# A Mamba-2 block on one core: another order of the 18 projected tiles of a step

## The chip, the core and the metric

The kernel runs on one core of one Trainium2 chip. The metric is the device time of one execution in microseconds. The engines are TensorE (PE; its weight loads are listed as PEld), VectorE (DVE), ScalarE (ACT), GpSimd (POOL) and SyncE (SP), which issues the DMAs. Each engine works through its own instructions in program order, and semaphores hold one engine back until another has done its part.

## The reference

Two residual layers on a tensor of 2 x 512 tokens x 512 channels. The first is the long one:

```python
x = x + _L0_attn_ref(_layernorm(x), ...)      # Mamba-2: in-projection, convolution, scan, gate, norm, out-projection
x = x + _L0_ffn_ref(_layernorm(x), ...)       # one 512 x 512 product with a sign matrix
# inside the first:
proj = hidden_states @ in_proj_w.T            # 512 -> gate 8192 | xBC 10240 | dt 128
xBC = silu(conv(xBC))                         # causal, 4 taps, one filter per channel
x, Bm, Cm = split(xBC)                        # x 8192, B and C 8 groups x 128 each
y = _ssd(x, Bm, Cm, D, dt, dt_bias)           # chunked scan, 128 heads of 64, chunks of 128 tokens
yg = y * silu(gate)
out = (yg * rsqrt(mean(yg**2 per group) + eps)) * norm_w
return out @ out_proj_w.T
```

Everything is float32. Each projection and out-projection product is made of three passes over operands split into a rounded high part and a remainder (`whi`, `wlo`, `hThi`, `hTlo`).

## The kernel before

The work goes in 16 steps: 2 batches x 8 groups of heads. A step of one group covers 512 tokens x 1024 channels of x and is cut into 8 slots (0 to 7): four chunks of 128 tokens, each in two halves of 8 heads. While the slots of a step scan that step's group, they project the next step's: 18 tiles of 128 channels x 512 tokens, 12 matmuls each. Eight tiles are gates (g), eight are x, one is B and one is C. `SLOT_TILES` says which tiles stand in which slot; every engine derives its order from it. All projected tiles go through a ring of three PSUM banks (`proj_ps`), and the weights through rings of three in SBUF (`wraw`, `whi`, `wlo`), so tile j can start only when tile j-3 has left its bank.

What a tile passes through: SP loads `wraw`; ACT copies it rounded to `whi` (`split_w`, L624); POOL makes `wlo = wraw - whi` (L781); PE runs 12 matmuls (L409). Then a gate leaves on ACT alone (L657), either as a plain copy or, from slot 6 on, through Silu; the gates that were copied (`RAW_GATES`, three of them) get one Silu together at the end of slot 7 (L674). A tile of x, B or C leaves on ACT with scale and bias of tap 0 (L651), and DVE adds three taps, reading the same PSUM bank (`convolve`, L1006), which is free only then. In slot 6 ACT runs Silu over the first half of x, the second half of x (L666, 128x2048 each) and B with C (L668).

In a slot PE does: the first projected tile; `prepare` for the next slot (x turned around, L508, and at even next slots B and the scores, L514 and L515); the other tiles; `scan` (L532, L537, and L545 for the state); at even slots `sum_squares` of the slot before (L495); and `out_project` of the slot before (L409 into `out_ps`). `prepare` waits for the Silu of the step's x, B and C. `sum_squares` waits for POOL's sum (L848), which follows from ACT's squares (L682), which follow in ACT's order the eight Exp of `decays` (L701) and `chunk_decays` (L689, L692); L692 waits for a small sum on DVE (L1063).

In slots 0 and 1 ACT and DVE also split the step's 8 tiles of the out-projection's weights, four in each slot: ACT L714, DVE L1052 (`split_o`), two before the slot's convolution and two behind it. The raw weights come through a ring of two buffers (`oraw`).

At the change of batch (slot 0 of step 7) PE puts its two projected tiles at the end of the slot, because the other batch's input has to be loaded first (`input_late`). The last step projects nothing.

Of the kernel before, what the change touches and what calls it, by code (L numbers as in the profile page):

```python
# [18 lines left out]
ACT = mybir.ActivationFunctionType  # L19

P = 128
B, T, H = 2, 512, 512
# [4 lines left out]
XT = GC // P  # L27
U = T // P
HH = HPG // 2
HT = XT // 2  # L30
HC = HH * HD
SLOTS = 2 * U
STEPS = B * G
NSLOT = STEPS * SLOTS
TAPS = 4
CONV = XT + 2
PT = CONV + XT

SLOT_TILES = ("xg", "xg", "xx", "xx", "xx", "BCg", "ggg", "gg")
TILES = "".join(SLOT_TILES)  # L40
FIRST_TILE = [len("".join(SLOT_TILES[:k])) for k in range(SLOTS + 1)]
IS_CONV = [t != "g" for t in TILES]
KIND_INDEX = [sum(c == IS_CONV[j] for c in IS_CONV[:j]) for j in range(PT)]
X_SILU_SLOT = 6

RAW_GATES = TILES[:FIRST_TILE[X_SILU_SLOT]].count("g")
LAST_FREE = STEPS % 2
# [9 lines left out]
def build(nc, x_d, w_d, wdt_d, par_d, dtb_d, ow_d, sign_d, scale_d, const_d, out_d):  # L57
    ctx = ExitStack()
    with ctx:
# [76 lines left out]
        def fn_tokens(f):  # L136
# [26 lines left out]
        tap0, taps, gate_up, x_silu, gate_silu = (sem("tap0"), sem("taps"), sem("gate_up"),  # L163
                                                   sem("x_silu"), sem("gate_silu"))
# [107 lines left out]
        def last_tap(step, c):  # L272

            return (TAPS - 1) * (CONV * step + c + 1)
# [126 lines left out]
        def _(pe):  # L401
# [95 lines left out]
            def prepare(sl):  # L497
                hf, u, p = sl.k % 2, sl.k // 2, sl.par
                tok = slice(u * P, (u + 1) * P)
                pe.wait_ge(x_silu, 3 * sl.s + 3)  # L500
                if sl.q0 == 0:
                    pe.wait_ge(dt_up, B)
                if sl.q0 > 0:
                    pe.wait_ge(xdt_up, sl.n())
                    if hf == 0:
                        pe.wait_ge(ms_up, START + sl.s * U + u - 1)
                for j in range(HT):
                    last = pe.transpose(xT_ps[:, j * P:(j + 1) * P], xs[p][:, hf * HT + j, tok], ident)  # L508
                last.then_inc(x_tr, 1)
                if hf == 0:  # L510
                    if sl.q0 > 0:
                        pe.wait_ge(seg_up, sl.n())
                        pe.wait_ge(btok_up, sl.s * U + u)
                    pe.transpose(btok_ps, bc[p][:, 0, tok], ident)  # L514
                    pe.matmul(scores_ps, bc[p][:, 0, tok], bc[p][:, 1, tok], start=True, stop=True).then_inc(scores_mm, 1)  # L515
# [78 lines left out]
        def _(act):  # L594
# [36 lines left out]

            def leave_projection(sl, j):
                p, c = 1 - sl.par, KIND_INDEX[j]
                act.wait_ge(proj_mm, PT * (sl.s + 1) + j + 1)
                if sl.q0 == 0:
                    act.wait_ge(dt_tr, B)
                if sl.q0 == 1:
                    act.wait_ge(dt_st, 16 * 2 * U * B)
                    act.wait_ge(cs_st, 16 * B)
                if IS_CONV[j]:  # L640

                    if c == 0:
                        act.wait_ge(par_ld[p], par_loads(sl, 1))
                        if sl.q0 >= 0:

                            act.wait_ge(y_lo, START + sl.s * SLOTS)
                            act.wait_ge(y_sq, START + sl.s * SLOTS)
                    if c == XT and sl.q0 >= 0:
                        act.wait_ge(scores_mm, START + U * sl.s)
                        act.wait_ge(cdec_up, START + READ * sl.s)  # L650
                    act.activation(conv_tile(p, c), proj_ps[j % RING][:], ACT.Identity,  # L651
                                   bias=par[p][:, PAR_B + c:PAR_B + c + 1],
                                   scale=par[p][:, c * TAPS + TAPS - 1:c * TAPS + TAPS]).then_inc(tap0, 1)
                else:
                    if c == 0 and sl.q0 >= 0:
                        act.wait_ge(y_gated, START + sl.s * SLOTS)
                    act.activation(gate[p][:, c], proj_ps[j % RING][:],  # L657
                                   ACT.Copy if c < RAW_GATES else ACT.Silu).then_inc(gate_up, 1)

            def silu_x(sl):  # L660

                p = 1 - sl.par
                for h in range(2):
                    act.wait_ge(taps, last_tap(sl.s + 1, (h + 1) * HT - 1))
                    v = xs[p][:, h * HT:(h + 1) * HT]
                    act.activation(v, v, ACT.Silu).then_inc(x_silu, 1)  # L666
                act.wait_ge(taps, last_tap(sl.s + 1, CONV - 1))
                act.activation(bc[p][:], bc[p][:], ACT.Silu).then_inc(x_silu, 1)  # L668

            def silu_gate(sl):  # L670
                p = 1 - sl.par
# [22 lines left out]
            def decays(sl):  # L694
                r = sl.k % 2
                ncs = dt_of(sl, 1)
                act.wait_ge(seg_masked, sl.n() + 1)
                act.wait_ge(dtcs_ld[sl.par], par_loads(sl, 0))
                for h in range(HH):

                    last = act.activation(seg[:, r, h], seg[:, r, h], ACT.Exp, bias=ncs[:, h:h + 1])  # L701
                last.then_inc(seg_exp, 1)
# [29 lines left out]
            def slot(sl):  # L732
                now, then = sl.tiles(), sl.at(1).tiles() if sl.q0 < NSLOT else range(0)
                w_first = 2 if sl.q0 in W_FIRST else 0
                split_w(sl.at(1), then[:w_first])
                if sl.q0 == -SLOTS:
                    norm_input(1)
                decays_first = 0 < sl.k < SLOTS - 1
                if sl.next and decays_first:
                    chunk_decays(sl.at(1))  # L740
                    decays(sl.at(1))
                if sl.prev:
                    gated(sl.at(-1))
                if sl.next and not decays_first:
                    chunk_decays(sl.at(1))
                feed_forward(sl, None, turn, None)
                if sl.cur and sl.q0 >= SLOTS and sl.k < 2:
                    split_o(sl, range(sl.k * HT, sl.k * HT + 2))
                early = min(1, len(now)) if sl.k < X_SILU_SLOT and sl.next and sl.q0 >= 0 else 0
                if early:  # L750
                    leave_projection(sl, now[0])
                if sl.next and not decays_first:
                    decays(sl.at(1))
                for i in range(RING):
                    for j in now[max(i, early):i + 1]:
                        leave_projection(sl, j)
                    split_w(sl.at(1), then[max(i, w_first):i + 1])
                    if i == 1 and sl.proj and sl.k == X_SILU_SLOT:
                        silu_x(sl)
                if sl.cur and sl.q0 >= SLOTS and sl.k < 2:  # L760
                    split_o(sl, range(sl.k * HT + 2, (sl.k + 1) * HT))
                if sl.proj and sl.k == SLOTS - 1:
                    silu_gate(sl)
                split_o(Slot(0), FIRST_O_SPLIT.get(sl.q0, ()))
                if sl.q0 == LAST + 2:
                    split_sign()
                first_stages(sl, {"turn": input_hi, "soft": soft_part})
# [111 lines left out]
        def _(dve):  # L879
# [115 lines left out]
            def convolve(sl, tiles):  # L995

                p = 1 - sl.par
                for j in tiles:
                    c = KIND_INDEX[j]
                    for tap in range(1, TAPS if IS_CONV[j] else 1):  # L1000
                        if tap == 1:
                            dve.wait_ge(tap0, CONV * (sl.s + 1) + c + 1)
                        else:
                            dve.wait_ge(taps, last_tap(sl.s + 1, c - 1) + tap - 1)
                        v = conv_tile(p, c)[:, tap:T]
                        dve.scalar_tensor_tensor(out=v, in0=proj_ps[j % RING][:, 0:T - tap],  # L1006
                                                 scalar=par[p][:, c * TAPS + TAPS - 1 - tap:c * TAPS + TAPS - tap],
                                                 in1=v, op0=ALU.mult, op1=ALU.add).then_inc(taps, 1)
# [101 lines left out]
                                         op1=ALU.add).then_inc(acc_up, 1)  # L1110

            def slot(sl):
                conv = sl.tiles() if sl.k < X_SILU_SLOT else range(0)
                if sl.next and leaves(sl.at(1)):
                    end_decay(sl.at(1))
                if sl.prev:
# [75 lines left out]
```

## Time and profile before

| | |
|---|---|
| median of 3 runs | 1675.24 us (1673.08 to 1677.93) |
| the profiled execution's own time | 1673.64 us, its span 1671.9 us |
| busy share of the span | PE 97%, DVE 82%, ACT 70%, POOL 62% |
| chain that ended last, by engine | PE 67%, DVE 13%, ACT 11%, issue 5%, POOL 2% |
| one undisturbed step | 98.1 us (from one Silu of B and C to the next) |
| first and last Silu of B and C | 80.1 and 1557.1 us |

The busy share of PE is the union of its matmuls, whose ends are modelled; where PE really stood still, the list of instructions in order of time names the idle time and what ended it in square brackets. The page's shares average over three kinds of stretches: a start of about 100 us, in which layer norm and the step sizes are computed beside the first group's projection; 15 steps with projection; and a last step with the feed-forward layer. What the order of tiles can change is read inside a step.

### The profile page before, as it was taken

How to read it: one execution, taken by the hardware profiler on the slowest of the kernel's cores; microseconds unless marked ns; L12 is line 12 of the kernel's file. 1: busy time of each engine (PE TensorE's matmuls, PEld its weight loads, DVE VectorE, ACT ScalarE, POOL GpSimd, SP SyncE). 2: the span in 40 equal slices, each digit the busy share in tenths (PEclk: the TensorE clock that was granted, in tenths of full speed). 3: DMA queues.
4: the chain of work that ended last, by engine and by line, in shares of the span. 5: the costliest groups of instructions: out<-in, count | busy, mean ns of one | idle time of the engine just before them, and what ended most of it. 6: DMA issues, size and time to landing. Idle time of an engine off the chain costs nothing.

```text
span 1671.9 us, 28685 instructions
## 1 busy us (share of the span) xinstructions
PE 1615.2 (97%) x9812; PEld 1284.8 (77%) x9812; DVE 1378.9 (82%) x1973; ACT 1174.4 (70%) x2339; POOL 1040.2 (62%) x1039
## 2 busy tenths in 40 slices
PE   6989999999999999998999999999999999999888
PEld 5768778787787878787787877878778787877676
DVE  6789696978969698894978969697896969889696
ACT  4676867678686776866677686767868677686752
POOL 2366675766667576674766667576676757667452
PEclk9999999999999999999999999999999999999999
DMA  3842333433333233333433333243333324343221
GB/s 119 212 133 89 118 119 98 137 106 114 114 110 124 94 130 106 127 114 122 133 104 124 104 117 120 96 140 104 114 114 110 123 95 131 101 131 108 76 102 38
DMA packets 104718, 191.08 MB, mean 114 GB/s; under 512 B 28544, under 2 KB 31744, under 8 KB 104064
## 3 DMA queue, kind: packets, MB, share of 16 engines
q1 hardware_dynamic: 104576, 189.26, 34.9%
q8 instruction: 80, 1.31, 0.3%
q14 instruction: 62, 0.51, 0.1%
HBM read 183.45 MB, written 5.77 MB: 113 GB/s over the span
## 4 chain that ended last, share of the span: by engine, by line
PE 67%; DVE 13%; ACT 11%; issue 5%; POOL 2%; DMA 1%; SPq 1%; DVEq 0%; ACTq 0%; POOLq 0%
PE proj_ps L409 33%; PE out_ps L409 17%; PE y_ps L532 5%; DVE olo L1052 5%; PE y_ps L537 4%; ACT seg L701 4%; PE st_ps L545 3%; PE xT_ps L508 2%; ACT ohi L714 1%; DVE xs L1006 1%; PE xT_ps L495 1%; ACT ysq L682 1%; ACT whi L624 1%; DVE cdec L1081 1%; ACT L692 1%
## 5 line engine op out<-in xcount | busy, mean ns | idle before, releaser
L781 POOL TENSOR_TENSOR wlo<-wraw,whi 128x512 fp32r<-128x512 f32 x288 | 368.0, 1295 | 213.0 <-ACT whi L624 213.0
L409 PE MATMUL proj_ps<-hThi,whi 128*128 128x512 f32 x1152 | 464.0, 403 | 10.9 <-POOL wlo L781 5.3
L409 PE MATMUL proj_ps<-hThi,wlo 128*128 128x512 f32 x1152 | 451.5, 392 | 0.0
L409 PE MATMUL proj_ps<-hTlo,whi 128*128 128x512 f32 x1152 | 450.1, 391 | 0.0
L701 ACT ACTIVATE seg<-seg,dtcs 128x128 f32<-128x128 f32 x1024 | 312.5, 388 | 90.6 <-POOL seg L813 90.6
L841 POOL TENSOR_TENSOR sq<-ysq 128x256 f32<-128x256 f32 x128 | 115.4, 901 | 324.3 <-ACT ysq L682 324.3
L1006 DVE SCALAR_TENSOR_TENSOR xs<-proj_ps,par,xs 128x511 f32<-128x511 f32 (+2 forms) x384 | 286.2, 746 | 25.8 <-ACT xs L651 16.7
L409 PEld LDWEIGHTS proj_ps<-hThi,whi 128*128 128x128 f32 x1152 | 217.5, 189 | 55.0 <-issue 7.2
L409 PEld LDWEIGHTS proj_ps<-hThi,wlo 128*128 128x128 f32 x1152 | 217.0, 188 | 47.4
L409 PEld LDWEIGHTS proj_ps<-hTlo,whi 128*128 128x128 f32 x1152 | 217.7, 189 | 42.9 <-issue 0.9
L409 PE MATMUL out_ps<-ohi,yhi 128*128 128x512 f32 x512 | 228.1, 446 | 0.4 <-DVE acc L1109 0.4
L409 PE MATMUL out_ps<-ohi,ylo 128*128 128x512 f32 x512 | 202.0, 395 | 0.0
L409 PE MATMUL out_ps<-olo,yhi 128*128 128x512 f32 x512 | 201.0, 393 | 0.0
L532 PE MATMUL y_ps<-seg,xdt 128*64 128x128 f32 x2048 | 190.4, 281 | 0.0
L624 ACT ACTIVATE whi<-wraw 128x512 fp32r<-128x512 f32 x288 | 177.2, 622 | 8.6 <-DMA wraw<-in_w 7.1
L1095 DVE TENSOR_TENSOR seg<-seg,misc_ps 128x1024 f32<-128x1024 f32 x128 | 155.2, 1212 | 19.3 <-ACT seg L701 19.3
L822 POOL TENSOR_TENSOR xs<-xs,par 128x512 f32<-128x512 f32 x128 | 146.6, 1145 | 39.2 <-issue 33.6
L1052 DVE SCALAR_TENSOR_TENSOR olo<-oraw,par,ohi 128x512 fp32r<-128x512 f32 x128 | 135.4, 1095 | 31.1 <-ACT ohi L714 29.7
L532 PEld LDWEIGHTS y_ps<-seg,xdt 128*64 128x64 f32 x2048 | 120.3, 138 | 43.5 <-issue 43.3
L537 PE MATMUL y_ps<-cdec,state 128*64 128x128 f32 x1536 | 149.7, 274 | 0.0
L813 POOL TENSOR_SCALAR_AFFINE_SELECT seg<-csb 128x1024 f32<-128x1024 f32 x128 | 147.6, 1153 | 0.0
L692 ACT ACTIVATE dend<-dend 128x8 f32<-128x8 f32 x96 | 20.1, 209 | 171.5 <-DVE dend L1063 171.1
(149 smaller groups left out, 2826.7 us busy)
## 6 DMA issues: line engine op xcount, KB each, us to landing
wraw<-in_w SPq DMA_DIRECT2D x288, 256.0 KB, 2.9
csb<-cs_scratch SPq DMA_DIRECT2D x128, 512.0 KB, 4.2
oraw<-in_ow SPq DMA_DIRECT2D x128, 256.0 KB, 2.7
out<-acc SPq DMA_DIRECT2D x8, 256.0 KB, 2.0
acc<-in_x SPq DMA_DIRECT2D x4, 256.0 KB, 3.7
acc<-in_x SPq DMA_DIRECT2D x1, 1024.0 KB, 7.8
hT_scratch<-ohi SPq DMA_DIRECT2D x1, 1024.0 KB, 5.0
hT_scratch<-olo SPq DMA_DIRECT2D x1, 1024.0 KB, 7.3
```

Source lines behind the costliest of these rows:

```text
L409: last = pe.matmul(out, a(kt), m(kt), start=start and kt == 0 and i == 0, stop=stop and kt == n_k - 1 and i == 2)
L532: last = pe.matmul(y_ps[i * HD:(i + 1) * HD, cols], xdt[:, r, h * HD:(h + 1) * HD], seg[:, r, h], start=True, stop=not reads(sl))
L537: last = pe.matmul(y_ps[i * HD:(i + 1) * HD, cols], state[:, hf, h * HD:(h + 1) * HD], cdec[:, r, h], start=False, stop=True)
L624: act.activation(whi[:, j % RING], wraw[:, j % RING], ACT.Copy).then_inc(w_hi, 1)
L701: last = act.activation(seg[:, r, h], seg[:, r, h], ACT.Exp, bias=ncs[:, h:h + 1])
L781: pool.tensor_tensor(wlo[:, j % RING], wraw[:, j % RING], whi[:, j % RING].bitcast(F32), ALU.subtract).then_inc(w_lo, 1)
L813: pool.affine_select(out=seg[:, r], in_=csb[:, r], compare_op=ALU.is_ge, fill=masked, base=0, pattern=[[0, HH], [1, P]], channel_multiplie ...
L822: pool.tensor_tensor(v, v, d.unsqueeze(2).to_broadcast([P, HT, P]), ALU.mult).then_inc(dx_up, 1)
L841: pool.tensor_tensor(sq2[:], ysq[:, 0:2], ysq[:, 2:4], ALU.add).then_inc(sq_part, 1)
L1006: dve.scalar_tensor_tensor(out=v, in0=proj_ps[j % RING][:, 0:T - tap], scalar=par[p][:, c * TAPS + TAPS - 1 - tap:c * TAPS + TAPS - tap], ...
L1052: dve.scalar_tensor_tensor(out=olo[:, c], in0=oraw[:, c % 2], scalar=par[sl.par][:, PAR_N + c:PAR_N + c + 1], in1=ohi[:, c].bitcast(F32), ...
L1095: dve.tensor_tensor(seg[:, r], seg[:, r], scores_ps.unsqueeze(1).to_broadcast([P, HH, P]), ALU.mult).then_inc(seg_up, 1)
```

## The change

The order of the 18 tiles over the slots becomes "gg gg xx xx xx BCg xxg gg" instead of "xg xg xx xx xx BCg ggg gg". So no tile with a convolution stands in slots 0 and 1; the last two tiles of x stand in slot 6. The Silu of x is parted: the first half of x and B with C still in slot 6, the second half in slot 7, ahead of that slot's two gates. Five gates instead of three are copied raw, and their common Silu moves from the end of slot 7 to the end of slot 6. `prepare` of slot 0 waits for two of the three Silu, that of the other slots for all. The weights are laid out in the new order by the host; their number and size stay.

```diff
-SLOT_TILES = ("xg", "xg", "xx", "xx", "xx", "BCg", "ggg", "gg")
+SLOT_TILES = ("gg", "gg", "xx", "xx", "xx", "BCg", "xxg", "gg")
...
-                pe.wait_ge(x_silu, 3 * sl.s + 3)
+                pe.wait_ge(x_silu, 3 * sl.s + (2 if sl.k == 0 else 3))
...
-            def silu_x(sl):
+            def silu_low_x(sl):
...
-                for h in range(2):
-                    act.wait_ge(taps, last_tap(sl.s + 1, (h + 1) * HT - 1))
-                    v = xs[p][:, h * HT:(h + 1) * HT]
-                    act.activation(v, v, ACT.Silu).then_inc(x_silu, 1)
+                act.wait_ge(taps, last_tap(sl.s + 1, LAST_LOW_X))
+                v = xs[p][:, 0:HT]
+                act.activation(v, v, ACT.Silu).then_inc(x_silu, 1)
+                act.wait_ge(taps, last_tap(sl.s + 1, LAST_BC))
+                act.activation(bc[p][:], bc[p][:], ACT.Silu).then_inc(x_silu, 1)
+
+            def silu_high_x(sl):
+                v = xs[1 - sl.par][:, HT:XT]
                 act.wait_ge(taps, last_tap(sl.s + 1, CONV - 1))
-                act.activation(bc[p][:], bc[p][:], ACT.Silu).then_inc(x_silu, 1)
+                act.activation(v, v, ACT.Silu).then_inc(x_silu, 1)
...
+                if sl.proj and sl.k == SLOTS - 1:
+                    silu_high_x(sl)
                 for i in range(RING):
...
                     if i == 1 and sl.proj and sl.k == X_SILU_SLOT:
-                        silu_x(sl)
+                        silu_low_x(sl)
...
-                if sl.proj and sl.k == SLOTS - 1:
+                if sl.proj and sl.k == X_SILU_SLOT:
                     silu_gate(sl)
```

What ACT does from slot 6 into slot 0 of the next step, before. The rows begin behind the squares of slot 6; `xs` L666 is the Silu of x, `gate` L674 the common Silu of the gates, `whi` the rounding of the weights of the tile that PE projects next.

```order
L657 ACT_TABLE_LOAD
L657 ACTIVATE gate<-proj_ps 128x512
L624 ACTIVATE whi<-wraw 128x512
L657 ACTIVATE gate<-proj_ps 128x512
L624 ACTIVATE whi<-wraw 128x512
L666 ACTIVATE xs<-xs 128x2048 x2
L668 ACTIVATE bc<-bc 128x1024
L657 ACTIVATE gate<-proj_ps 128x512
...
L657 ACT_TABLE_LOAD
L657 ACTIVATE gate<-proj_ps 128x512
L624 ACTIVATE whi<-wraw 128x512
```

The same place of the changed kernel, whose lines are numbered anew (L657 is now the leaving of x, L663 that of a gate, L628 the rounding of weights, L671 and L678 the two Silu of x, L684 that of the gates):

```order
L657 ACTIVATE xs<-proj_ps,par 128x512
L628 ACTIVATE whi<-wraw 128x512
L671 ACT_TABLE_LOAD
L671 ACTIVATE xs<-xs 128x2048
L673 ACTIVATE bc<-bc 128x1024
L663 ACTIVATE gate<-proj_ps 128x512
L684 ACTIVATE gate<-gate 128x2560
...
L678 ACT_TABLE_LOAD
L678 ACTIVATE xs<-xs 128x2048
L663 ACTIVATE gate<-proj_ps 128x512
L628 ACTIVATE whi<-wraw 128x512
```

The table load of slot 6 now stands behind the second tile, one Silu of half of x has gone from slot 6 to slot 7, and there it stands ahead of the first `whi` of the next slot 0. The gates' Silu stands in slot 6.

What DVE does in the second half of slot 1 and on into slot 2, before (`olo` L1052 is `split_o`, `xs` L1006 the convolution, `seg` the scores, `dend` L1063 the first instruction of slot 2):

```order
L1052 SCALAR_TENSOR_TENSOR olo<-oraw,par,ohi 128x512 x2
L1071 TENSOR_TENSOR xdt<-xT_ps,dtcs 128x512
L1089 COPY btok<-misc_ps 128x128
L1006 SCALAR_TENSOR_TENSOR xs<-proj_ps,par,xs 128x511
L1006 SCALAR_TENSOR_TENSOR xs<-proj_ps,par,xs 128x510
L1006 SCALAR_TENSOR_TENSOR xs<-proj_ps,par,xs 128x509
L1095 TENSOR_TENSOR seg<-seg,misc_ps 128x1024
L1052 SCALAR_TENSOR_TENSOR olo<-oraw,par,ohi 128x512 x2
L1063 TENSOR_TENSOR dend<-csb,dtcs 128x8
```

And in the changed kernel:

```order
L1065 SCALAR_TENSOR_TENSOR olo<-oraw,par,ohi 128x512 x2
L1084 TENSOR_TENSOR xdt<-xT_ps,dtcs 128x512
L1102 COPY btok<-misc_ps 128x128
L1108 TENSOR_TENSOR seg<-seg,misc_ps 128x1024
L1065 SCALAR_TENSOR_TENSOR olo<-oraw,par,ohi 128x512 x2
L1076 TENSOR_TENSOR dend<-csb,dtcs 128x8
```

The three taps are gone from here, and in the same way from slot 0; they stand in slot 6 now.

## Rows read from the trace of the kernel before

**Rows 1.** The page, part 1: busy time, share of the span, instructions.

```profile
PE 1615.2 (97%) x9812; PEld 1284.8 (77%) x9812; DVE 1378.9 (82%) x1973; ACT 1174.4 (70%) x2339; POOL 1040.2 (62%) x1039
```

**Rows 2.** Stretch of 100 us: length, each engine's busy us, granted clock, DMA share, GB/s.

```profile
250.00:350.00 100.00, 99.40 (x611) 79.19 (x610) 84.66 (x119) 73.73 (x149) 64.97 (x65) 1.00 0.35 112
```

**Rows 3.** Who waited for whom: us in total, times, longest.

```profile
DVE ms L1102 <- PE xT_ps L495: 90.9, 16, 6.0
...
PE xT_ps L495 <- POOL sqs L848: 8.5, 14, 0.7
```

**Rows 4.** PE in time, slots 0 and 2: start, us, instruction [idle before].

```profile
678.65 0.39 PE L409 MATMUL proj_ps<-hThi,whi 128*128 128x512 f32 x1
...
686.63 0.38 PE L495 MATMUL xT_ps<-const,sqs 128*128 128x128 f32 x2
...
710.35 0.49 PE L495 MATMUL xT_ps<-const,sqs 128*128 128x128 f32 x2 [0.60 <-POOL sqs L848]
```

**Rows 5.** POOL in time, slot 2.

```profile
708.50 0.73 POOL L841 TENSOR_TENSOR sq<-ysq 128x256 f32<-128x256 f32 x1 [4.39 <-ACT ysq L682]
...
709.84 0.46 POOL L848 TENSOR_TENSOR sqs<-sqs,sq 128x128 f32<-128x128 f32 x1
```

**Rows 6.** ACT in time, slots 1 and 2.

```profile
699.90 0.73 ACT L714 ACTIVATE ohi<-oraw,par 128x512 fp32r<-128x512 f32 x1 [0.94 <-DMA oraw<-in_ow]
701.39 0.73 ACT L714 ACTIVATE ohi<-oraw,par 128x512 fp32r<-128x512 f32 x1 [0.76 <-DMA oraw<-in_ow]
...
704.76 0.21 ACT L692 ACTIVATE dend<-dend 128x8 f32<-128x8 f32 x1 [1.70 <-DVE dend L1063]
704.88 2.44 ACT L701 ACTIVATE seg<-seg,dtcs 128x128 f32<-128x128 f32 x8
```

**Rows 7.** DVE in time, slots 0 and 1.

```profile
684.45 2.30 DVE L1006 SCALAR_TENSOR_TENSOR xs<-proj_ps,par,xs 128x511 f32<-128x511 f32 x3
...
698.85 2.30 DVE L1006 SCALAR_TENSOR_TENSOR xs<-proj_ps,par,xs 128x511 f32<-128x511 f32 x3
...
702.19 2.46 DVE L1052 SCALAR_TENSOR_TENSOR olo<-oraw,par,ohi 128x512 fp32r<-128x512 f32 x2
```

**Rows 8.** ACT in time, slots 6 and 7.

```profile
659.94 0.60 ACT L657 ACTIVATE gate<-proj_ps 128x512 f32<-128x512 f32 x1 [1.16 <-PE proj_ps L409]
...
660.95 3.70 ACT L666 ACTIVATE xs<-xs 128x2048 f32<-128x2048 f32 x2
...
665.50 0.58 ACT L657 ACTIVATE gate<-proj_ps 128x512 f32<-128x512 f32 x1
667.80 0.63 ACT L680 ACTIVATE yhi<-xs 128x512 fp32r<-128x512 f32 x1 [1.71 <-PE out_ps L409]
...
672.83 1.28 ACT L657 ACT_TABLE_LOAD   x1
...
674.62 0.62 ACT L624 ACTIVATE whi<-wraw 128x512 fp32r<-128x512 f32 x1
```

**Rows 9.** Groups of ACT, shapes apart: count | busy us, mean ns | idle before.

```profile
L651 ACT ACTIVATE xs<-proj_ps,par 128x512 f32<-128x512 f32 x128 | 98.0, 766 | 23.5 <-PE proj_ps L409 23.0
...
L674 ACT ACTIVATE gate<-gate 128x1536 f32<-128x1536 f32 x16 | 23.8, 1487 | 0.0
```

**Rows 10.** POOL in time, slots 7 and 0.

```profile
675.32 2.54 POOL L781 TENSOR_TENSOR wlo<-wraw,whi 128x512 fp32r<-128x512 f32 x2 [4.94 <-ACT whi L624]
...
683.46 0.79 POOL L848 TENSOR_TENSOR sqs<-sqs,sq 128x128 f32<-128x128 f32 x1
```

**Rows 11.** PE in time, the start.

```profile
29.29 0.47 PE L409 MATMUL proj_ps<-hThi,whi 128*128 128x512 f32 x1 [2.37 <-DVE xs L1006]
...
98.39 2.08 PE L545 MATMUL st_ps<-xdtd,btok 128*128 128x512 f32 x2 [4.01 <-POOL xdtd L830]
```

**Rows 12.** PE in time, slot 0 of step 7, the change of batch.

```profile
779.97 1.12 PE L545 MATMUL st_ps<-xdtd,btok 128*128 128x512 f32 x2 [1.58 <-POOL xdtd L830]
782.76 0.77 PE L495 MATMUL xT_ps<-const,sqs 128*128 128x128 f32 x2 [1.66 <-DVE xdt L1071]
```

More of the change, by code:

```diff
@@ L44 @@
 X_SILU_SLOT = 6
+CONVS = [t for t in TILES if t != "g"]
+CONV_TILE = [{"x": CONVS[:n].count("x"), "B": XT, "C": XT + 1}[t] for n, t in enumerate(CONVS)]
+LAST_LOW_X, LAST_BC = CONV_TILE.index(HT - 1), CONV_TILE.index(XT + 1)
 RAW_GATES = TILES[:FIRST_TILE[X_SILU_SLOT]].count("g")
@@ L633, in leave_projection @@
                 p, c = 1 - sl.par, KIND_INDEX[j]
+                if IS_CONV[j]:
+                    c = CONV_TILE[c]
                 act.wait_ge(proj_mm, PT * (sl.s + 1) + j + 1)
                 if sl.q0 == 0:
-                    act.wait_ge(dt_tr, B)
+                    act.wait_ge(cs_mm, B)
                 if sl.q0 == 1:
@@ L748, in slot @@
                     split_o(sl, range(sl.k * HT, sl.k * HT + 2))
-                early = min(1, len(now)) if sl.k < X_SILU_SLOT and sl.next and sl.q0 >= 0 else 0
+                early = min(1, len(now)) if sl.k <= X_SILU_SLOT and sl.next and sl.q0 >= 0 else 0
                 if early:
@@ L998, in convolve @@
                 for j in tiles:
-                    c = KIND_INDEX[j]
-                    for tap in range(1, TAPS if IS_CONV[j] else 1):
+                    n = KIND_INDEX[j]
+                    c = CONV_TILE[n]
+                    for tap in range(1, TAPS):
                         if tap == 1:
-                            dve.wait_ge(tap0, CONV * (sl.s + 1) + c + 1)
+                            dve.wait_ge(tap0, CONV * (sl.s + 1) + n + 1)
                         else:
-                            dve.wait_ge(taps, last_tap(sl.s + 1, c - 1) + tap - 1)
+                            dve.wait_ge(taps, last_tap(sl.s + 1, n - 1) + tap - 1)
                         v = conv_tile(p, c)[:, tap:T]
@@ L1112, in slot @@
             def slot(sl):
-                conv = sl.tiles() if sl.k < X_SILU_SLOT else range(0)
+                conv = [j for j in sl.tiles() if IS_CONV[j]]
                 if sl.next and leaves(sl.at(1)):
@@ L1167 @@
     convs = by_group(w[inter:2 * inter], w[2 * inter:2 * inter + G], w[2 * inter + G:2 * inter + 2 * G])
-    w_g = np.stack([(convs if IS_CONV[j] else gates)[:, KIND_INDEX[j]] for j in range(PT)], axis=1)
+    w_g = np.stack([convs[:, CONV_TILE[KIND_INDEX[j]]] if IS_CONV[j] else gates[:, KIND_INDEX[j]]
+                    for j in range(PT)], axis=1)
     cw = f(L0_attn_conv_w).reshape(-1, P, TAPS)
```

## The prediction

> **What bounds the kernel now.** I read the page's busy shares first: PE is busy for 97% of the span [rows 1]. A stretch in the middle shows more: PE 99.40 of 100 us at full clock, DVE 85, ACT 74, POOL 65 [rows 2]. There the other engines matter only where they make PE wait, so the next view is the list of who waited for whom. For PE inside the steps it has one entry that repeats: `sum_squares` (L495) on POOL's sum, 8.5 us in 14 waits [rows 3], one of about 0.60 us per step, in slot 2 [rows 4]. A step takes 98.1 us; without this wait PE would need 97.5. So inside the steps at most 8.5 us are to be had, about 0.5%. The rest of PE's idle time lies at the start, at the change of batch and in the last step.
>
> Following the wait back in order of time: POOL's sum ends at 710.30; its first part started at 708.50 behind ACT's squares, for which POOL had stood idle for 4.39 us [rows 5]. ACT came to the squares late because its eight Exp (2.44 us) started at 704.88, behind a small Exp that had waited 1.70 us for DVE's `dend` [rows 6]. DVE came to `dend` at 704.6, when its last two `split_o` of slot 1 ended (702.19 + 2.46) [rows 7]. In slots 0 and 1 DVE carries four `split_o` and a convolution each.
>
> **The change part by part.**
>
> *Slots 0 and 1 lose a convolution each.* That is 2.30 us of DVE at 684.45 and 2.30 at 698.85 [rows 7]. Not all of it arrives at `dend`. In slot 0, the `split_o` behind the convolution need ACT's `ohi`, so the slot's end hardly moves. In slot 1 the last two need `ohi` that ended at 700.63 and 702.12, both behind a DMA [rows 6]. So DVE's first of them can start at about 700.6 and its second at 702.1, instead of 702.19 for the pair; at half of 2.46 us each the pair ends at 703.3 and not at 704.65. I take 1.3 us. The bounds are 0, if the DMA comes later, and 2.3, if it comes earlier as well. The whole chain, `dend`, Exp, squares, sum, moves by that much, since ACT waits at 704.76 and POOL at 708.50 for nothing else. 1.3 is more than 0.60: the wait goes in all its 14 places, **-8.5 us**. What is late next there is PE itself, with 0.7 us to spare.
>
> *Slot 6 gains two convolutions* of 2.3 us each. They lie in DVE's idle time: in slot 6 DVE waits 6.0 us for PE's `sum_squares`, 90.9 us over 16 steps [rows 3], against 4.6 of new work. PE needs the two banks only in slot 7, behind `scan` and `out_project` of slot 6. I cost them at nothing; without that cover each would cost PE up to 2.3 us a step.
>
> *ACT in slot 6.* The two leaving tiles are x instead of g: 0.77 for 0.60 us [rows 8, 9]. The table load moves from ahead of the first tile, where the wait for PE's second tile (1.16 us, [rows 8]) hid most of it, to behind the second tile: 1.30 us on ACT's own path, at the 1.28 of the load's row. One of two Silu of half of x goes: 3.70 / 2 = 1.85. The leaving of the third tile, which ended at 666.08 [rows 8], then ends about 0.2 earlier, at 665.9. Behind it comes the gates' Silu, now of five tiles: 1.487 for three [rows 9], and by the step from there to 3.70 / 2 for four about 0.4 a tile, so 2.3 us. ACT is through at 668.0 or 668.1, where it now starts slot 7 at 667.80, on a wait for PE [rows 8]. Slot 7 starts 0.2 us late.
>
> *ACT in slot 7.* The Silu of the second half of x, 1.85 us, stands between the table load at 672.83 and the first `whi` of the next slot 0, which started at 674.62 [rows 8]. With the 0.2 that `whi` is 2.05 us later. POOL waits for just this (4.94 us idle) and makes `wlo` in 2.54 / 2 = 1.27 us from 675.32 [rows 10]: ready at 676.6 before, at 678.65 after. PE's first matmul that needs it starts at 678.65 [rows 4], with its weight load 0.2 earlier. So the change uses up all the spare time of this place: a **new wait of about 0.15 us** (0.05 to 0.25). It comes in the 13 steps whose slot 0 projects in the usual way and has a step before it: 2.0 us. Behind it on POOL stand the two `wlo`, `skip`, `mask`, `decayed` and the sum for `sum_squares` of slot 0, which ended at 684.25 [rows 10] against PE's need at 686.63 [rows 4]: 2.4 us to spare, 2.05 used. **+2.0 us**, with 0 and 8 as the bounds: 0 if the Silu starts earlier than I have it, 8 if POOL also loses 0.4 to 0.5 us to DVE (first rival).
>
> POOL's instructions are stretched where DVE works beside them: the same L848 takes 0.79 us in slot 0 and 0.46 in slot 2 [rows 5, 10]. The Trainium skill ("SBUF — State Buffer", section "SBUF: two separate sides") says that DVE and GpSimd share one pair of ports as an exclusive lock, so that the later instruction waits for the whole of the earlier one. The rows agree in kind. By that rule a `wlo` that meets one of DVE's instructions would be late by the rest of it, and the sum would be nearer to the first rival's; by the `wlo` rows, 1.27 us also beside DVE, it stays at 2.0.
>
> *The start.* The first tile is a gate now, so PE's fourth tile need not wait for the first one's convolution: 2.37 us [rows 11]. Whether this lead lives until the stretch ends is decided at PE's wait of 4.01 us for POOL's `decayed` [rows 11], which hangs on ACT by way of `whi` and the Exp. ACT carries two more x tiles of 0.17 each shortly ahead of it, so I take 2.37 - 0.3, **-2.1 us**. The bounds are 0, all of it swallowed by the Silu of x in slot -1, and -4.0, the whole wait.
>
> *The change of batch.* Here PE comes early to `scan` and `sum_squares`, which wait for POOL, 1.58 and 1.66 us [rows 12]. The 2.05 us of ACT in slot 7 go straight through POOL to the first of these; DVE's missing convolution and the shorter leaving of a gate give 0.2 to 0.4 back: **+1.6 us**, bounds 0 and +4.
>
> *The end.* The last step projects nothing, so there is no convolution to move in it and no `whi` behind the moved Silu: 0, within 1 us.
>
> **Sum.** -8.5 + 2.0 - 2.1 + 1.6 = -7.0 us. The profiled execution took 1673.64 us, its span 1671.9; 1673.64 - 7.0 = 1666.6. It stands 1.6 us below the median of the runs, so the time to be measured is 1675.24 - 7.0 = **1668.2 us**.
>
> **The rivals.**
>
> *The new place takes what the old one gives.* At slot 0 of each step there are two tight spots behind one another on POOL, one 0.15 us short, one 0.35 to spare. If POOL's chain is stretched there as L848 is (0.79 - 0.46 = 0.33 us for one short instruction, [rows 5, 10]), PE waits about 0.6 a step: 13 x 0.6 = 7.8 for 2.0. -8.5 + 7.8 - 2.1 + 1.6 = -1.2, **1674 us**. For it: POOL and DVE meet there. Against it: the `wlo` rows keep to 1.27 us beside DVE.
>
> *The change doesn't do what it says.* DVE's last `split_o` may follow the DMA, not the convolution [rows 6]; if the two `ohi` come 1 us later, the wait in slot 2 stays. 0 + 2.0 - 2.1 + 1.6 = +1.5, **1676.7 us**. Against it: the loads are released by the first two `split_o` of slot 1, which move by nothing or earlier.
>
> *Slower: the switch to Silu costs more in its new place.* In slot 6 the table load stood under a wait; now it stands in ACT's chain to PE's weights, and slot 7's is followed by a long Silu. If a switch costs twice its row there, 1.28 us more, all of it arrives at `wlo`: 13 x (0.15 + 1.28) = 18.6, and 2.9 at the change of batch. -8.5 + 18.6 - 2.1 + 2.9 = +10.9, **1686 us**. It decides as soon as ACT's `whi` is 2.6 us late instead of 2.05. Against it: from the load at 672.83 to the `whi` at 674.62 there are 1.79 us, and the load's 1.28 with a gate of 0.6 fill them.
> The Trainium skill ("ScalarE: Activation LUTs", section "What ACT_TABLE_LOAD costs") puts a switch at 1283 ns for the load and some 1380 ns for a drain. The row agrees with the load; of a drain behind it, it shows nothing.
>
> *Nothing new at slot 0 and nothing lost at the change of batch:* -8.5 - 2.1 = -10.6, **1664.6 us**.
>
> **How the numbers follow.** Forecast 0.50 (its own range 1664 to 1672), the new wait takes the gain 0.22, the old wait stays 0.13, slower by the switch 0.10, nothing new 0.05. The range takes in the first three and the last and reaches into the slower one: 1661 to 1680. A measurement of this kernel tells about 0.3%, 5.0 us, from no change. Faster by more: most of the forecast, the last case and a little of the first rival, 0.53. Within: the rest of the forecast and nearly all of the first two rivals, 0.35. Slower: 0.12.
>
> **What the profile after would show.** Right: no wait of L495 on POOL in slot 2; DVE's `dend` of slot 2 about 1.3 us earlier against PE; `whi` of slot 0's first tile about 2 us later, a wait of PE for `wlo` at slot 0 of 0.05 to 0.25 us; DVE's two convolutions in slot 6 done before `sum_squares` there; a step of 97.7 us. Wrong: a step of 98.1 or more; the slot-2 wait still there; a wait of PE on `taps` in slot 7 or on the Silu of x at `prepare` of slot 1; a start or a change of batch that moves by more than 4 us.

## The result and the profile after

The changed kernel takes 1667.22 us (median of 6 runs, 1666.15 to 1668.19) against 1674.61 for the kernel before (6 runs on the same chip, 1672.22 to 1677.93): a ratio of 0.9953, 95% interval 0.9941 to 0.9966. The forecast was 1668.2. The profiled execution took 1667.44 us, its span 1665.7.

The page's busy shares stay within a point of [rows 1]; the same stretch of 100 us as in [rows 2] no longer shows any idle PE:

```profile
PE 1621.8 (97%) x9812; PEld 1286.1 (77%) x9812; DVE 1379.3 (83%) x1973; ACT 1188.3 (71%) x2339; POOL 1047.7 (63%) x1039
...
250.00:350.00 100.00, 100.00 (x611) 79.37 (x610) 85.35 (x121) 74.10 (x146) 67.53 (x67) 1.00 0.35 112
```

In the list of who waited for whom, the 14 waits for POOL's sum of [rows 3] are gone but for one of 0.5 us (`sum_squares` is L499 now). Two single waits are long instead, one in the start (L512 on the Silu of the second half of x) and one at the change of batch (L549 on `decayed`):

```profile
PE proj_ps L413 <- POOL wlo L793: 4.6, 3, 2.2
PE xT_ps L512 <- ACT xs L678: 3.7, 1, 3.7
PE st_ps L549 <- POOL xdtd L842: 3.7, 1, 3.7
...
PE xT_ps L499 <- POOL sqs L860: 0.5, 1, 0.5
```

Measured from one Silu of B and C to the next, an ordinary step went from 98.13 to 97.73 us. The two profiled executions, cut at the same events, against the prediction's terms:

| | predicted | measured |
|---|---|---|
| start, to the second Silu of B and C (173.9 to 170.9 us) | -2.1 | -3.0 |
| 13 ordinary steps | 13 x (-0.60 + 0.15) = -5.9 | -4.9 |
| the step with the change of batch (107.5 to 108.8) | -0.6 + 1.6 = +1.0 | +1.3 |
| from the last Silu of B and C to the end (114.8 to 115.1) | 0 | +0.3 |
| sum | -7.0 | -6.3 |

The list of waits hides a rest. In order of time around slot 2 (step 6), first the kernel before, then the changed one:

```profile
708.63 1.13 PE L545 MATMUL st_ps<-xdtd,btok 128*128 128x512 f32 x2
...
710.60 0.48 PE L409 MATMUL out_ps<-ohi,yhi 128*128 128x512 f32 x1
```

```profile
704.16 1.12 PE L549 MATMUL st_ps<-xdtd,btok 128*128 128x512 f32 x2
705.28 0.49 PE L499 MATMUL xT_ps<-const,sqs 128*128 128x128 f32 x2
705.53 0.48 PE L413 MATMUL out_ps<-ohi,yhi 128*128 128x512 f32 x1
```

From the state's matmul to `sum_squares` there are 1.72 us before (with the row at 710.35 of [rows 4]) and 1.12 after. In the slots where nothing is waited for the same two starts lie 0.96 apart, and `out_project` follows 0.14 later, not 0.25. So the wait cost 0.76 + 0.11 = 0.87 us a step before, not the 0.60 that the square bracket shows, and about 0.26 are left although no bracket shows them. The starts are measured; the ends are modelled.

The chain into it, from the changed kernel's DVE, POOL and ACT (slots 1 and 2; `decayed` is POOL's product that makes `xdtd`):

```profile
695.88 2.84 DVE L1065 SCALAR_TENSOR_TENSOR olo<-oraw,par,ohi 128x512 fp32r<-128x512 f32 x2 [0.69 <-ACT ohi L724]
698.65 1.00 DVE L1076 TENSOR_TENSOR dend<-csb,dtcs 128x8 f32<-128x8 f32 x1
...
698.16 1.47 POOL L842 TENSOR_TENSOR xdtd<-xdt,dend 128x512 f32<-128x512 f32 x1
...
699.69 0.21 ACT L702 ACTIVATE dend<-dend 128x8 f32<-128x8 f32 x1 [1.58 <-DVE dend L1076]
...
703.42 0.73 POOL L853 TENSOR_TENSOR sq<-ysq 128x256 f32<-128x256 f32 x1 [3.79 <-ACT ysq L692]
```

Against slot 6's `sum_squares` (664.45 us before, 659.78 after) DVE reached `dend` at 40.14 before and 38.87 after: 1.27 us earlier. But before it took 0.15 us and now 1.00, and ACT's Exp behind it came only 0.4 earlier (40.32 to 39.91), and so did the end of POOL's sum (45.85 to 45.45). `dend` ends 0.02 us after POOL's `decayed` (698.16 + 1.47). In the trace of the changed kernel, 17 of the 34 `dend` between 200 and 760 us took over 0.18 us, and each of the 17 ended 0.02 us after the end of a POOL instruction. In the trace before it was so for 11 of 34, in other slots: the sign was there to be read.

### The profile page after: what moved, and what is told of

It reads as the page before. It is cut to its first block, busy times and chain, and to the rows that moved or that the text cites. A ratio compares the mean times of both kernels' runs of the same rounds, so it can differ in the third digit from the quotient of the medians.

```text
span 1665.7 us, 28686 instructions
## 1 busy us (share of the span) xinstructions
PE 1621.8 (97%) x9812; PEld 1286.1 (77%) x9812; DVE 1379.3 (83%) x1973; ACT 1188.3 (71%) x2339; POOL 1047.7 (63%) x1039
## 4 chain that ended last, share of the span: by engine, by line
PE 89%; ACT 4%; DVE 3%; issue 2%; POOL 1%; DMA 1%; SPq 0%; DVEq 0%; ACTq 0%; POOLq 0%
PE proj_ps L413 45%; PE out_ps L413 20%; PE y_ps L536 7%; PE st_ps L549 5%; PE y_ps L541 5%; PE xT_ps L512 3%; PE xT_ps L499 1%; ACT seg L711 1%; DVE olo L1065 1%; PE misc_ps L519 1%; DMA oraw<-in_ow 1%; ACT ohi L724 0%; PE misc_ps L518 0%; ACT whi L628 0%; ACT L702 0%
## 5 line engine op out<-in xcount | busy, mean ns | idle before, releaser
L853 POOL TENSOR_TENSOR sq<-ysq 128x256 f32<-128x256 f32 x128 | 121.1, 946 | 316.7 <-ACT ysq L692 316.7
L1065 DVE SCALAR_TENSOR_TENSOR olo<-oraw,par,ohi 128x512 fp32r<-128x512 f32 x128 | 146.1, 1177 | 61.2 <-ACT ohi L724 61.2
L628 ACT ACTIVATE whi<-wraw 128x512 fp32r<-128x512 f32 x288 | 177.0, 621 | 10.5 <-DMA wraw<-in_w 6.6
L825 POOL TENSOR_SCALAR_AFFINE_SELECT seg<-csb 128x1024 f32<-128x1024 f32 x128 | 154.5, 1207 | 0.0
L1060 DVE TENSOR_TENSOR ylo<-xs,yhi 128x512 fp32r<-128x512 f32 x128 | 90.3, 705 | 62.4 <-ACT yhi L690 61.8
```

Source lines behind the costliest of these rows:

```text
L628: act.activation(whi[:, j % RING], wraw[:, j % RING], ACT.Copy).then_inc(w_hi, 1)
L825: pool.affine_select(out=seg[:, r], in_=csb[:, r], compare_op=ALU.is_ge, fill=masked, base=0, pattern=[[0, HH], [1, P]], channel_multiplie ...
L853: pool.tensor_tensor(sq2[:], ysq[:, 0:2], ysq[:, 2:4], ALU.add).then_inc(sq_part, 1)
L1065: dve.scalar_tensor_tensor(out=olo[:, c], in0=oraw[:, c % 2], scalar=par[sl.par][:, PAR_N + c:PAR_N + c + 1], in1=ohi[:, c].bitcast(F32), ...
```

## The experiments

Step and slot figures are from each run's trace; times of kernels run once are single runs. "Slot 2's wait" is the excess over 0.96 + 0.14 us as above.

**The Silu of the second half of x moved out of slot 0's way.** To the end of slot 6, and the gates' Silu to the end of slot 7.

```diff
-                if sl.proj and sl.k == SLOTS - 1:
-                    silu_high_x(sl)
...
                 if sl.proj and sl.k == X_SILU_SLOT:
+                    silu_high_x(sl)
+                if sl.proj and sl.k == SLOTS - 1:
                     silu_gate(sl)
```

> The changed kernel with the Silu of the second half of x at the end of slot 6 and the gates' Silu back at the end of slot 7; tile order as changed. Theory (ScalarE's chain to the weights makes the new wait at slot 0): the first whi of slot 0 comes about 2.0 us earlier against PE, the 0.21 us per step at slot 0 goes, a step takes 97.5 us instead of 97.73, and the change of batch loses about 1.6 us less; 13 x 0.21 + 1.6 = 4.3 us under the changed kernel, about 1663 us. Rival (POOL's instructions, stretched beside DVE, make it): the wait at slot 0 stays at 0.15 or more, a step at 97.7, the time within 2 us of the changed kernel's 1667.2.

Measured: 1667.06 us (4 runs), ratio 0.995 (0.9934 to 0.9967), as the change itself. Slot 0's wait is gone: from the last matmul of `out_project` to `prepare` it is 3.15 us in the changed kernel (673.75 to 676.90) and 2.95 here (676.10 to 679.05). The step stays at 97.73, because the 0.2 us came back in slot 2:

```profile
706.31 1.12 PE L549 MATMUL st_ps<-xdtd,btok 128*128 128x512 f32 x2
707.63 0.49 PE L499 MATMUL xT_ps<-const,sqs 128*128 128x128 f32 x2 [0.20 <-POOL sqs L860]
```

1.32 us between the two starts instead of 1.12. Slot 2's chain of DVE, ACT and POOL runs at its own pace through slots 0 and 1; when PE loses 0.2 us in slot 0, it waits 0.2 less in slot 2. The expected 97.5 fell. At the start and the change of batch this arrangement is no better: the second Silu of B and C comes at 173.3 instead of 170.9 us, the step with the change of batch takes 110.2.

**Only one of the two convolutions taken out.** Slot 1 free (slot 0 keeps one), then slot 0 free:

```diff
-SLOT_TILES = ("gg", "gg", "xx", "xx", "xx", "BCg", "xxg", "gg")
+SLOT_TILES = ("xg", "gg", "xx", "xx", "xx", "BCg", "xgg", "gg")
...
+SLOT_TILES = ("gg", "xg", "xx", "xx", "xx", "BCg", "xgg", "gg")
```

> One part alone: order xg gg xx xx xx BCg xgg gg, so only slot 1 is without a convolution and slot 0 keeps one. Theory (slot 1's convolution makes PE wait in slot 2; slot 0's lies behind ScalarE's ohi): the wait of L499 on POOL in slot 2 is gone as in the changed kernel (0.2 us or less left of 0.6), a step takes 97.5 to 97.7 us (slot 0's new wait shrinks as well, since the gates' Silu is a tile shorter and the table load is hidden again). Rival (DVE's whole load of slots 0 and 1 counts, each convolution about half): 0.3 us or more of the wait stay, a step 97.8 to 97.9.

> The other part alone: order gg xg xx xx xx BCg xgg gg, so only slot 0 is without a convolution and slot 1 keeps one. Theory (slot 1's convolution counts): the wait of L499 in slot 2 stays at 0.4 to 0.6 us, a step takes 97.9 to 98.1 us. Rival (each convolution counts half): 0.3 us stay, a step 97.7 to 97.8.

Measured: both steps 97.95 us; 1673.54 and 1668.93 us. With slot 1 free, DVE reaches `dend` at 39.10 instead of 40.14, but `dend` again takes 1.00, beside `decayed`. With slot 0 free it reaches it at 39.95, and it takes 0.15, since `decayed` has just ended (39.48). At the chain's end either gives about 0.2 us. The two times lie further apart than the steps: the step with the change of batch took 111.6 us in the first of these single runs and 109.0 in the second, and the stretch behind the last Silu of B and C 117.1 and 115.2.

**A known delay in slot 0.** The gates' Silu also put into slot 7, ahead of the Silu of x and of `whi`:

```diff
                 if sl.proj and sl.k == SLOTS - 1:
+                    silu_gate(sl)
                     silu_high_x(sl)
...
-                if sl.proj and sl.k == X_SILU_SLOT:
-                    silu_gate(sl)
```

> The changed kernel with the gates' common Silu (2.3 us) moved from the end of slot 6 to slot 7, ahead of the Silu of x and so ahead of the first whi of slot 0. Theory (no spare time is left between ScalarE's whi and PE at slot 0, each further microsecond passes on whole): whi is 2.1 us later, PE's wait at slot 0 grows from 0.2 to about 2.3 us, a step takes 99.8 us, 13 x 2.1 = 27 us more and 2 more at the change of batch, about 1696 us. Rival (there is still slack, as the weight load and POOL's order give some back): a step under 99.2, under 1688 us.

Measured: 1694.7 us; most steps 99.42. ACT's path to `wlo` carries straight through to PE:

```profile
584.93 2.52 POOL L792 TENSOR_TENSOR wlo<-wraw,whi 128x512 fp32r<-128x512 f32 x2 [8.97 <-ACT whi L628]
...
586.25 0.50 PE L413 MATMUL proj_ps<-hThi,whi 128*128 128x512 f32 x1 [1.86 <-POOL wlo L792]
```

From the last matmul of `out_project` to `prepare` it is 5.11 us here, against 2.95 in the first experiment, so slot 0 is 2.16 longer than without a wait; slot 2's wait is zero: 99.42 - 2.16 = 97.26. So once slot 0 has a wait larger than what slot 2 would lose, it alone counts.

**`dend` ahead of the last two `split_o`,** in the changed kernel:

```diff
-                if sl.next and leaves(sl.at(1)):
+                if sl.next and leaves(sl.at(1)) and not (sl.q0 >= SLOTS and sl.k == 2):
                     end_decay(sl.at(1))
...
+                if sl.cur and sl.q0 >= SLOTS and sl.k == 1:
+                    end_decay(sl.at(2))
                 if sl.cur and sl.q0 >= SLOTS and sl.k < 2:
                     split_o(sl, range(sl.k * HT + 2, (sl.k + 1) * HT))
```

> The changed kernel with one small instruction of DVE moved: `dend` of slot 2 is issued in slot 1 ahead of the last two `split_o`, where it stood behind them. Theory: what is left of slot 2's wait comes from the place of `dend`: it started 1.27 us earlier in the changed kernel but took 1.00 us instead of 0.15 beside POOL's `decayed`, so only 0.42 arrived. Moved ahead, it is done some 3 us before POOL's `decayed` begins, ACT's Exp no longer waits for it, POOL's sum is about 1 us earlier and slot 2 has no wait (about 0.16 us in the changed kernel). Step: PE's own 97.36 plus the 0.21 of slot 0's wait for `wlo` = 97.57 us, instead of 97.73. Rival: something else than `dend` holds ACT or POOL in slot 2; then the sum comes when it came and the step stays at 97.73.

Measured: 1659.17 us, step 97.47 us. Slot 2 has no wait left:

```profile
692.42 0.58 DVE L1076 TENSOR_TENSOR dend<-csb,dtcs 128x8 f32<-128x8 f32 x1
...
701.48 1.12 PE L549 MATMUL st_ps<-xdtd,btok 128*128 128x512 f32 x2
702.44 0.38 PE L499 MATMUL xT_ps<-const,sqs 128*128 128x128 f32 x2
702.58 0.47 PE L413 MATMUL out_ps<-ohi,yhi 128*128 128x512 f32 x1
```

0.96 and 0.14 us, and POOL's sum 1.09 us earlier. The 0.26 that went is more than the expected 0.16, by the 0.10 behind `sum_squares`; PE's own step is therefore 97.26, not 97.36. In its new place `dend` took 0.58 us and ended 0.02 behind POOL's `wlo` (691.68 + 1.30). It was done 2.5 us before `decayed` started (695.47), so no semaphore makes `dend` wait for that `decayed`.

**The same with the Silus of the first experiment,** then with the Silus of the start left as in the changed kernel. The third run was to leave those of the step before the change of batch as well. Its edit puts back those of step G - 1 = 7, one step too late: the change of batch is in slot 0 of step 7, and this step's Silus come behind it, in slots 6 and 7.

```diff
+                in_7 = sl.s in (-1, G - 1)
+                if in_7 and sl.proj and sl.k == SLOTS - 1:
+                    silu_high_x(sl)
...
+                if not in_7 and sl.proj and sl.k == X_SILU_SLOT:
+                    silu_high_x(sl)
+                if sl.proj and sl.k == (X_SILU_SLOT if in_7 else SLOTS - 1):
                     silu_gate(sl)
```

> As the run before, and the Silu of the second half of x at the end of slot 6 with the gates' Silu at the end of slot 7, as in the first experiment. Theory: both places are free, slot 0's wait of 0.21 us (taken away by the Silu's place) and slot 2's (taken away by `dend`): step 97.36 to 97.4 us, 13 x 0.35 = 4.6 us less than the first experiment, so about 1662.5 us. Rival: the 0.2 us that moved to slot 2 in the first experiment moves on to a third place; step 97.6 to 97.7, about 1667.

> As the run before for the 16 steps, but with the Silus of the start where the changed kernel has them. Theory: the start of the changed kernel comes back, 2.4 us less than with the first experiment's arrangement there, and the steps keep 97.36 to 97.4: about 1660 us. Rival: the start's 2.4 us are lost again at the next place where PE waits for ACT, so no difference from the run before.

> As the run with the start kept, and with the Silus of the step before the change of batch where the changed kernel has them too (second half of x in slot 7, gates in slot 6). Theory: the step at the change of batch took 107.0 us with the changed kernel's arrangement and the earlier `dend`, 108.1 and 0.4 more in the next step with the other one; so 1.2 to 1.5 us less, about 1656.3 us, with the ordinary steps at 97.26. Rival: what is gained there is lost again at the end or in the first slots of the new batch: 1657.6 as the run before.

Measured: 1658.23, 1657.64 and 1656.78 us (4, 4 and 5 runs); ratios 0.9909 (0.989 to 0.9929), 0.9898 (0.9882 to 0.9913) and 0.9905 (0.9891 to 0.9919). Each beats both kernels; among the three the intervals overlap. All have steps of 97.26 us: now nothing takes the 0.2 us of slot 0 back. With the start left alone the second Silu of B and C comes at 170.5 instead of 173.5 us, and 2.1 of these 3.0 are still there at the last one. The third expectation was not tested: ahead of the change of batch this kernel is the second one, with the same waits there (1.59, 1.67 and 2.16 us; in the second 1.59, 1.66 and 2.17) and a step of 108.2 us, not 107.0 (in the second 108.1). What the changed kernel's Silus are worth there stays open. Nor was the 107.0 a safe figure to expect. Three kernels with the changed kernel's Silus ahead of the change (the changed kernel, the one with `dend` early and the last one below) have the same two waits there, 3.66 and 2.17 us, and yet steps of 108.8, 107.0 and 108.1. The last two differ in the granted clock (last column but two), which is at 0.50 (1.2 GHz) for 3.4 us with `dend` early and for 6.8 us in the last experiment below. These two rows are the two stretches:

```profile
774.20:777.60 3.40, 3.16 (x6) 1.49 (x7) 0.93 (x2) 0.00 (x0) 1.82 (x3) 0.50 0.46 153
```

```profile
774.90:781.70 6.80, 5.02 (x10) 2.96 (x11) 2.75 (x3) 0.53 (x1) 3.64 (x5) 0.50 0.40 131
```

Each of these kernels was profiled once, so 107.0 can't be put down to the place of the Silus.

**The kernel before with nothing but `dend` moved.**

```diff
-                if sl.next and leaves(sl.at(1)):
+                if sl.next and leaves(sl.at(1)) and not (sl.q0 >= SLOTS and sl.k == 2):
...
+                if sl.cur and sl.q0 >= SLOTS and sl.k == 1:
+                    end_decay(sl.at(2))
```

> The kernel before, with its tiles in their old order, and only `dend` of slot 2 issued ahead of the last two `split_o` of slot 1. Theory: the wait in slot 2 (0.60 to 0.77 us a step) is made by the place of `dend` behind the `split_o`, not by the convolutions of slots 0 and 1 as such; with `dend` earlier ACT's Exp starts at least 1 us sooner and the wait is gone: step 97.36 to 97.5, 13 to 14 places by 0.6 to 0.77 = 8 to 11 us, so 1664 to 1666 us, as much as the whole change. Rival: DVE's load is what counts, the last `split_o` are later by the instruction put ahead of them and something behind them is late next; step 97.9 or more, 1671 or more.

Measured: 1673.38 us (11 runs), ratio 0.9999 (0.999 to 1.0007). My theory fell: step 98.12, slot 2's wait as it was, although the Exp are nearly 2 us earlier. What came next, on ACT, DVE, POOL and PE:

```profile
702.38 0.19 ACT L692 ACTIVATE dend<-dend 128x8 f32<-128x8 f32 x1
...
706.28 0.63 ACT L680 ACTIVATE yhi<-xs 128x512 fp32r<-128x512 f32 x1 [1.37 <-DVE xs L1025]
...
707.51 0.68 DVE L1047 TENSOR_TENSOR ylo<-xs,yhi 128x512 fp32r<-128x512 f32 x1
...
707.58 1.20 POOL L841 TENSOR_TENSOR sq<-ysq 128x256 f32<-128x256 f32 x1 [4.34 <-ACT ysq L682]
...
709.90 0.49 PE L495 MATMUL xT_ps<-const,sqs 128*128 128x128 f32 x2 [0.58 <-POOL sqs L848]
```

ACT now waits 1.37 us for DVE's `finish_y` (L1025, the product of y and its gate), which stands behind the same `split_o`. Its squares are 0.49 earlier, but POOL's first part of the sum takes 1.20 instead of 0.73: it meets `y_low` (L1047, the remainder of y) and ends 0.59 us after it. DVE's queue holds this chain in two ways, through `dend` and through `finish_y`, `times_c` (the product of C and the decays) and `y_low`; the second is as late as the first.

**Which convolution holds the second way?** The two orders with one convolution taken out, each with `dend` early (the edits shown above, together).

> Only slot 1 without a convolution (slot 0 keeps one, slot 6 gets one), and `dend` of slot 2 ahead of the last two `split_o`. Theory: in slot 2 DVE's own queue holds POOL's sum in two ways, by `dend` (for ACT's Exp) and by `finish_y`, `times_c` and `y_low` behind the last `split_o` (POOL's first part of the sum ended 0.59 us after `y_low` in the run of the kernel before with the earlier `dend`, as in the changed kernel with it). With slot 1's convolution away the last `split_o` ends 1.1 us sooner than with it (39.18 against 40.28 us from slot 6's `sum_squares`, in the second experiment and the kernel before), so `y_low` ends at about 42.9 and the first part of the sum at 43.5, 0.6 before PE would wait: no wait in slot 2, and none in slot 0 as in the second experiment: step 97.26 to 97.35 us against 97.95 without the earlier `dend`. Rival: both convolutions have to go from in front of it; step 97.6 or more.

> Only slot 0 without a convolution (slot 1 keeps one, slot 6 gets one), and `dend` of slot 2 ahead of the last two `split_o`. Theory: slot 1's convolution still stands in front of the last `split_o`, which end at 40.1 to 40.2 us after slot 6's `sum_squares`, `y_low` at 43.8 and POOL's first part of the sum at 44.4, as in the changed kernel without the earlier `dend` (44.38): a wait of about 0.3 us is left, step 97.5 to 97.7 us. Rival: slot 0's convolution alone is as good as slot 1's; step 97.26 to 97.35.

Measured: slot 1 free 1661.76 us and a step of 97.26; slot 0 free 1667.46 and 97.95, just as with `dend` late. First slot 1 free, then slot 0 free (DVE, POOL, PE):

```profile
700.43 0.69 DVE L1060 TENSOR_TENSOR ylo<-xs,yhi 128x512 fp32r<-128x512 f32 x1
...
700.51 1.20 POOL L853 TENSOR_TENSOR sq<-ysq 128x256 f32<-128x256 f32 x1 [2.22 <-ACT ysq L692]
...
703.34 0.38 PE L499 MATMUL xT_ps<-const,sqs 128*128 128x128 f32 x2
```

```profile
701.42 0.69 DVE L1060 TENSOR_TENSOR ylo<-xs,yhi 128x512 fp32r<-128x512 f32 x1
...
701.49 1.20 POOL L853 TENSOR_TENSOR sq<-ysq 128x256 f32<-128x256 f32 x1 [4.33 <-ACT ysq L692]
...
703.82 0.49 PE L499 MATMUL xT_ps<-const,sqs 128*128 128x128 f32 x2 [0.36 <-POOL sqs L860]
```

From slot 6's `sum_squares` the first part of the sum ends at 43.51 (expected 43.5) and at 44.59 (expected 44.4; the wait left is larger than expected, 0.64 for 0.3). All eight combinations together:

| convolution in front of slot 2 | `dend` late: slot 2's wait | `dend` early |
|---|---|---|
| in slots 0 and 1 (before) | 0.87 | 0.85 |
| in slot 1 only | 0.64 | 0.64 |
| in slot 0 only | 0.68 | 0 |
| none (the change) | 0.26 | 0 |

Each edit alone is worth little or nothing; slot 1's convolution and `dend` together are worth all of it, and then slot 0's convolution costs nothing.

**Is it `decayed` that stretches `dend`?** In the changed kernel POOL does this one `decayed` for half the heads; the other half of the product is left out.

```diff
+                n = HH // 2 if sl.q0 > SLOTS and sl.k == 2 else HH
-                pool.tensor_tensor(heads(xdtd[:, r]), heads(xdt[:, r]), ...
+                pool.tensor_tensor(heads(xdtd[:, r])[:, 0:n], heads(xdt[:, r])[:, 0:n], ...
```

> The changed kernel with POOL's `decayed` of slot 2 done for the first half of the heads only, so half of that product is left out. Theory: DVE's `dend` in slot 2 took 1.00 us because it can't end before POOL's `decayed` beside it: its end stood 0.02 us behind that instruction's end in all 6 ordinary steps of the first batch. With half the work `decayed` ends about 0.5 us sooner, at 39.4 us after slot 6's `sum_squares` instead of 39.85; `dend` ends 0.02 behind it and takes 0.5 us instead of 1.00; ACT's Exp and POOL's sum come 0.4 to 0.5 sooner, so slot 2 has no wait left and the step is 97.47 us (97.26 and slot 0's 0.21) instead of 97.73. Rival: the 1.00 us is `dend`'s own in its place behind `split_o`; it ends at 39.88 as before, whenever `decayed` ends, and the step stays at 97.73.

Measured: 1663.34 us, step 97.47. On DVE and POOL:

```profile
698.48 0.57 DVE L1078 TENSOR_TENSOR dend<-csb,dtcs 128x8 f32<-128x8 f32 x1
...
697.98 1.04 POOL L843 TENSOR_TENSOR xdtd<-xdt,dend 128x256 f32<-128x256 f32 x1
```

`decayed` ends 0.43 us sooner (39.42 from slot 6's `sum_squares`), `dend` with it, at 0.57 us in place of 1.00, and slot 2's wait is gone. Nothing on DVE was touched.

## Why the prediction came out, step by step

- **Slot 2: the number held, the steps behind it did not.** The prediction let `dend` and "the whole chain" move by 1.3 us and left PE 0.7 to spare. `dend` did start 1.27 earlier, but 0.4 arrived, since it now fell beside `decayed`; and nothing was to spare, as the wait was 0.87 and not 0.60. Two terms were mis-sized: the duration of `dend` in its new place (0.15 taken, 1.00 measured) and the wait. That slot 2 nevertheless lost 0.61, the size predicted for the whole wait, is chance: 0.4 from the earlier sum, and 0.2 because PE comes later from slot 0.
- **Slot 0.** Predicted 0.15 us (0.05 to 0.25), measured 0.20; `whi` 2.01 us later against slot 6's `sum_squares`, predicted 2.05. To add it to slot 2's gain was wrong: while slot 2's wait stands, PE gets slot 0's back there, as the first experiment shows, and the step gains what the chain gained, 0.4 us. Only with `dend` early does slot 0 cost its 0.21 (97.47 against 97.26). The two errors, a gain taken too large and a loss counted that was none, stood against one another.
- **A rule weighed in the wrong place.** The prediction held the exclusive lock of the Trainium skill ("SBUF — State Buffer", section "SBUF: two separate sides") against `wlo`, which indeed kept its pace (2.54 us for two, as in [rows 10]). That section puts the lock on DVE instructions with two inputs in SBUF, against a GpSimd instruction that reads SBUF, for the whole of the one that came first. The rows agree: `dend` and `y_low` have two such inputs and wait or are waited for; the convolution, with one input in PSUM, keeps its 0.75 us each. The rows of before to ask it of were these, POOL's `decayed` and DVE's `dend`:

```profile
702.63 1.48 POOL L830 TENSOR_TENSOR xdtd<-xdt,dend 128x512 f32<-128x512 f32 x1
...
704.58 0.15 DVE L1063 TENSOR_TENSOR dend<-csb,dtcs 128x8 f32<-128x8 f32 x1
```

  `decayed` ends at 704.11, `dend` at 704.73: `dend` could come only 0.6 us earlier, not 1.3. `decayed` itself then came 0.2 later than before, which leaves the 0.4.
- **Slot 6** cost nothing, as said: DVE waits 1.5 us there for PE's `sum_squares`, where it waited up to 6.0 [rows 3].
- **The start** gave 3.0 for 2.1 (2.8 by PE's `sum_squares` of the same slot, 173.80 to 171.00). The fourth tile's wait of 2.37 us [rows 11] is gone, as forecast. So is the wait of 4.01 us for `decayed` [rows 11], and one of 3.73 for the Silu of the second half of x stands earlier, at 90.70. The size is not clear of the scatter between single executions: in the five traces with this start the second Silu of B and C lies between 168.94 and 172.19 us. What the Silus' place does is clear of it: from the first to the second Silu of B and C it is 94.0 us in these five and 96.8 in the two with the first experiment's arrangement there.
- **The change of batch:** +1.3 for +1.0. The first wait of [rows 12] grew by 2.08, to 3.66 us, as forecast; the second, 1.66, which the prediction let stand but for 0.2 to 0.4, is gone. So the waits explain 0.4. Around the end of the long one the clock is at 1.2 GHz for 6.8 us, where it was for 3.4; no run separates what that costs. That the sum was close here is luck.
- **The sum,** -7.0 predicted against -6.3 in the profiled executions (the medians lie 7.4 apart): 0.9 more at the start, 1.0 less in the steps, 0.6 less at the batch change and the end. The rival that the new wait takes what the old one gives was off in size, but it had the kernel right in one thing: the gain is limited where POOL and DVE meet, though in slot 2 and not in slot 0. The rival with the dearer switch to Silu fell: in slot 7 the table load took 1.28 us (from 668.37), the Silu behind it started at 669.66, and `whi` came 2.01 later, not 2.6.

## What to carry to other kernels

When work is taken from in front of a chain, ask of each instruction that now starts earlier what stands beside it there, and whether the two exclude each other; the old trace usually shows the same instruction stretched in some other slot. Follow every way in which a queue holds the waiting engine before pricing one: here two ways were equally late, and an edit to either alone gave nothing or a part. Size a wait by the distance of starts against a place without one, not by the idle time in the row, and don't add two waits of one engine when a side chain with its own pace sets the second.

## What the runs showed of the hardware

A DVE instruction of 8 elements per partition, 0.15 us alone, took 1.00 us beside a POOL instruction of 1.47 us, and 0.57 beside the same one with half its work (1.04 us); it ended 0.02 us behind that instruction both times. The granted clock is the other surprise: with the gates' Silu first, PE stood idle for the same 1.86 us in slot 0 of every ordinary step, yet in three of 13 the clock then fell to 1.2 GHz for 3.4 us and the step took about 101.0 us for 99.42. One of them, the stretch with PE idle and the stretch behind it (granted clock 1.00 and 0.51):

```profile
482.00:486.00 4.00, 2.14 (x10) 1.46 (x9) 0.58 (x1) 3.98 (x8) 2.05 (x2) 1.00 0.00 0
487.00:490.00 3.00, 3.00 (x10) 2.31 (x9) 1.93 (x3) 1.90 (x5) 3.00 (x3) 0.51 0.59 211
```

What tells those three steps from the ten others no run here shows.
